# An audio tower kernel: new instruction orders on all engines between x's last chunk and the LSTM

## The edit

VectorE, GpSimd, ScalarE and TensorE each get a new list from the twelfth piece of the pooling on. The first half's rows are projected and normalised between the last four pieces. A layernorm is split: its statistics stand apart from its normalisation, VectorE normalises the even tiles, ScalarE the odd ones (with a bias of minus mean times inverse root that VectorE makes), and the second half's inverse root that VectorE worked out itself goes to GpSimd, as the others. The scales of the feed-forward weights leave the middle part and stand in LSTM steps 0 and 1, their rounding in steps 1 to 3 two pieces at a time. The steps of the rows' quantisation are made on VectorE instead of ScalarE for tiles 0 to 5. On TensorE the projection of the last chunk, the turns and the second half's products are placed between other work, and the last two expert groups stand behind the LSTM's first input product, with four warming matmuls ahead of its loop. Functions that are only cut into parts and called by new names (`tok_rows`, `tok_gain`, `tok_offset`, `exp_keys`, `expert_pair`, `mixed`, `expert_groups` and others) are left out of the diff; their instructions are those of before.

```diff
-        dif = arena[:, 27104:28128].rearrange("p (c r) -> p c r", c=DC)
+        difs = [arena[:, o:o + 1024].rearrange("p (c r) -> p c r", c=DC) for o in (8192, 27104)]
...
+            sp.wait_ge(mix_ready, 6)
...
+            for n in range(12):
+                deviations(n)
             inverse_root(0, GT)
+            position_rows()
+            deviations(12)
+            deviations(13)
+            deviations(14)
+            inverse_root(0, GT)
+            differences(0, 0)
+            differences(0, 1)
+            deviations(15)
+            clear_pads()
+            inverse_root(GT, GT)
+            inverse_root(GT, GT)
+            differences(1, 0)
+            differences(1, 1)
+            experts_low(0)
+            experts_low(1)
+            experts_low(2)
+            experts_low(3)
+            pool.wait_ge(bias_high, 1)
+            pool.tensor_tensor(bias_parts[:, 1], rows[0:1, 3, :], bias_parts[:, 0].bitcast(F32), ALU.subtract
+                               ).then_inc(bias_low, 1)
+            inverse_root(0, GT)
+            low_rows(0)
+            for n in range(16):
+                add_scaled(n)
+            inverse_root(GT, GT)
+            for n in range(16, 26):
+                add_scaled(n)
             low_rows(1)
+            for n in range(26, GT * E):
+                add_scaled(n)
+            inverse_root(0, GT)
+            inverse_root(GT, 2)
+            inverse_root(GT + 2, 2)
...
-            weights_unit(0)
-            weights_unit(1)
-            weights_round(0)
-            inverse_root(GT, 2)
-            weights_round(1)
-            weights_unit(2)
-            inverse_root(GT + 2, 2)
             for t in range(T):
                 if t >= 4 and t % 2 == 0:
                     inverse_root(t // 2 - 2, 1)
-                if t + 2 < WP:
+                if t == 0:
+                    weights_unit(0)
+                    weights_unit(1)
+                elif t < 4:
+                    weights_round(2 * t - 2)
+                    weights_unit(2 * t)
+                    weights_round(2 * t - 1)
+                    if t < 3:
+                        weights_unit(2 * t + 1)
+                elif t + 2 < WP:
...
+            norms = [0]
+            def odd_rows(j0, n):
+                norms[0] += 1
+                e.wait_ge(norm_scales, norms[0])
+                for j in range(j0 + 1, j0 + n, 2):
+                    e.activation(xn[:, j], h[:, j], ACT.Identity, bias=rs[:, 3, j:j + 1], scale=rs[:, 1, j:j + 1]
+                                 ).then_inc(normed, 1)
...
+            def high_rows(g):
+                e.wait_ge(xt2_ready, g + 1)
+                if g:
+                    e.wait_ge(expert_ready, GT * E // 2 * g)
+                    e.wait_ge(x_split, g)
+                e.activation(x_parts[0], xt[:, :, g * GR:(g + 1) * GR], ACT.Identity).then_inc(x_high, 1)
...
+            for n in range(12):
+                if n % 4 == 0 and n:
+                    keep_conv(n // 4 - 1)
+                squares(n)
+                if n % 4 == 1 and n > 4:
+                    deviation(n // 4 - 1)
+            keep_conv(2)
+            squares(12)
+            squares(13)
+            deviation(2)
+            odd_rows(0, GT)
+            squares(14)
+            evacuate_xtp(0)
+            evacuate_xtp(1)
+            keep_conv(3)
+            squares(15)
+            decay()
+            exp_keys(0)
+            deviation(3)
+            exp_gates(0)
+            odd_rows(GT, GT)
+            evacuate_xtp(2)
+            evacuate_xtp(3)
+            experts_top(0)
+            experts_top(1)
+            experts_top(2)
+            experts_top(3)
+            bias_row()
+            exp_keys(1)
+            odd_rows(0, GT)
+            exp_gates(1)
+            keep_rows(0)
+            high_rows(0)
+            exp_logits(0)
+            keep_gates(0)
+            for m in range(9):
+                scale_pair(m)
+            odd_rows(GT, GT)
+            for m in range(9, 13):
+                scale_pair(m)
+            keep_rows(1)
+            for m in range(13, 16):
+                scale_pair(m)
+            high_rows(1)
+            exp_logits(1)
+            keep_gates(1)
+            odd_rows(0, GT)
+            odd_rows(GT, 2)
+            keep_third(0)
+            odd_rows(GT + 2, 2)
+            keep_third(1)
...
-                if t >= 5 and t % 2:
-                    row_magnitudes((t - 5) // 2)
...
-            def rsqrt(j0, n):
-                v, y, t = rs[:, 0, j0:j0 + n], rs[:, 1, j0:j0 + n], rs[:, 2, j0:j0 + n]
-                link(e.tensor_scalar(v, mv[:, j0:j0 + n, 1], EPS, None, ALU.add))
-                link(e.tensor_scalar(t.bitcast(I32), v.bitcast(I32), 1, None, ALU.logical_shift_right))
-                link(e.tensor_scalar(y.bitcast(I32), t.bitcast(I32), -1.0, RSQRT_SEED, ALU.mult, ALU.add))
-                for _ in range(3):
-                    link(e.tensor_tensor(t, y, y, ALU.mult))
-                    link(e.scalar_tensor_tensor(t, t, -0.5, v, ALU.mult, ALU.mult))
-                    link(e.scalar_tensor_tensor(y, t, 1.5, y, ALU.add, ALU.mult))
-            def normalize(dst, src, j):
-                return e.tensor_scalar(dst, src, mv[:, j, 0:1], rs[:, 1, j:j + 1], ALU.subtract, ALU.mult)
-            def layernorm(dst, src, j0, n, done, own=False):
-                if own:
-                    stats(src, j0, n)
-                    rsqrt(j0, n)
-                else:
-                    stats(src, j0, n, variance_ready)
-                    inverse_root()
-                for j in range(j0, j0 + n):
-                    normalize(dst(j), src(j), j).then_inc(done, 1)
+            def normalize(src, j0, n, done):
+                inverse_root()
+                e.scalar_tensor_tensor(rs[:, 3, j0:j0 + n], mv[:, j0:j0 + n, 0], -1.0, rs[:, 1, j0:j0 + n], ALU.mult,
+                                       ALU.mult).then_inc(norm_scales, 1)
+                for j in range(j0, j0 + n, 2):
+                    e.tensor_scalar(xn[:, j], src(j), mv[:, j, 0:1], rs[:, 1, j:j + 1], ALU.subtract, ALU.mult
+                                    ).then_inc(done, 1)
...
+            def mix(g, i):
+                if g == 0:
+                    e.wait_ge(ss_ready, 12 + (i > 0))
+                if i == 0:
+                    e.wait_ge(dif_ready, 2 * g + 2)
                 if g:
-                    e.wait_ge(kvr_ready, 3 * g)
-                e.wait_ge(dif_ready, 2 * g + 2)
-                for i, m in enumerate((xk, xv, xr)):
-                    for cc in range(DC):
-                        e.scalar_tensor_tensor(m[:, cc], dif[:, cc], cols[:, 3 + i, cc:cc + 1],
-                                               xtp[:, cc, g * GR:(g + 1) * GR], ALU.mult, ALU.add).then_inc(mix_ready, 1)
+                    e.wait_ge(kvr_ready, i + 1)
+                for cc in range(DC):
+                    e.scalar_tensor_tensor((xk, xv, xr)[i][:, cc], difs[g][:, cc], cols[:, 3 + i, cc:cc + 1],
+                                           xtp[:, cc, g * GR:(g + 1) * GR], ALU.mult, ALU.add).then_inc(mix_ready, 1)
...
-            mixes(0)
-            tok_rest(1)
+            for n in range(12):
+                sums_maxima(n)
+                if n >= 2:
+                    square_sums(n - 2)
+            tok_rows(range(0, 4))
+            row_stats(0)
+            sums_maxima(12)
+            square_sums(10)
+            sums_maxima(13)
+            tok_gain(0)
+            sums_maxima(14)
+            tok_offset(0)
+            row_stats(0)
+            square_sums(11)
+            first_norm(0)
+            sums_maxima(15)
+            square_sums(12)
+            square_sums(13)
+            mix(0, 0)
+            square_sums(14)
+            mix(0, 1)
+            square_sums(15)
+            mix(0, 2)
             weighted_values(0)
-            states(0)
-            mixes(1)
+            states(0, 0)
+            tok_rows(range(4, 8))
+            row_stats(1)
+            tok_gain(1)
+            tok_offset(1)
+            row_stats(1)
+            states(0, GS // 2)
+            first_norm(1)
             denominator(0)
+            numerator(0)
+            invert(0)
             quotient(0)
-            weights_scales(0)
-            after_wo(0)
+            first_state()
+            mix(1, 0)
+            add_rows(0)
+            mix(1, 1)
+            row_stats(0)
+            mix(1, 2)
+            second_norm(0)
             weighted_values(1)
-            softmax(0)
-            states(1)
+            states(1, 0)
+            states(1, GS // 2)
+            logits(0)
+            gates(0)
             denominator(1)
+            numerator(1)
             expert_bias(0)
+            invert(1)
             quotient(1)
-            weights_scales(1)
-            after_wo(1)
-            e.wait_ge(scaled_used, GT * E)
-            third_norm(0, GT)
-            softmax(1)
-            expert_sums(1, (0,))
+            add_rows(1)
```

(179 more changed lines are left out.)

247 lines of the change are left out of this document (107 added, 140 removed).

## The computation

```python
def tok(x, ...):                      # 16 positions -> 1 row
    blocks = x.reshape(64, 16, 16, 256)
    conv_out = einsum('bnkd,odk->bno', blocks, conv_w) + conv_b
    std_pool = sqrt(((blocks - mean) ** 2).sum(2) / 15);  max_pool = blocks.max(2)
    h = concat([conv_out, std_pool, max_pool]) @ proj_w.T + proj_b
    return layernorm(h) * ln_g + ln_b + pos_table[:16]

def rwkv(x, ...):                     # xx is x one step earlier
    k, v, r = ((x * mix + xx * (1 - mix)) @ W.T for each of k, v, r)
    a, b = ew * a + exp(k) * v, ew * b + exp(k)          # scan over the steps
    return (sigmoid(r) * (eu * exp(k) * v + a) / (eu * exp(k) + b)) @ Wo.T

def moe(x, ...):                      # 8 experts, each 256x256
    g = softmax(x @ gate_w + gate_b); w = g * (g >= 0.1); w = w / w.sum()
    return sum(w[:, e:e+1] * (x @ expert_w[e] + expert_b[e]) for e in range(8))

def slstm(x, ...):                    # two layers, 16 steps, then projection, gelu, skip, layernorm
def fp4_ffn(x, ...):                  # blocks of 16 quantised to fp4, of rows and of weights; inner 704

h = tok(x)
h = h + rwkv(layernorm(h)); h = h + moe(layernorm(h))
h = h + slstm(layernorm(h)); h = h + fp4_ffn(h)
```

## The kernel as it stood

| | |
|---|---|
| time before, median of 3 runs | 521.13 us (518.4 to 521.75) |
| the profiled execution's own time | 518.48 us |
| span of its profile | 516.7 us |
| TensorE matmul busy | 459.5 us (89%), 1936 instructions |
| VectorE busy | 390.7 us (76%), 702 instructions |
| ScalarE busy | 182.8 us (35%), 376 instructions |
| GpSimd busy | 203.9 us (39%), 198 instructions |
| chain that ended last | PE 45%, DVE 33%, ACT 9%, DMA 5%, issue 4%, POOL 3% |

### Its profile

The page is one execution under the profiler, slowest core; times in us unless marked ns, Lnnn a source line. Parts: engine busy times, 40 slices in busy tenths (PEclk is TensorE's granted clock), DMA queues, the critical chain, the costliest instruction groups (busy, mean ns, idle before and its releaser), DMA issues.

```text
span 516.7 us, 5617 instructions
## 1 busy us (share of the span) xinstructions
PE 459.5 (89%) x1936; PEld 295.7 (57%) x1936; DVE 390.7 (76%) x702; ACT 182.8 (35%) x376; POOL 203.9 (39%) x198
## 2 busy tenths in 40 slices
PE   5999999999889698995998689999988899599997
PEld 4778888888744255764776223333323333388774
DVE  2489999699858995999678376876878576567882
ACT  0123433232311311244100235566464556443431
POOL 0445555257330272088502333324324321245552
PEclk9999999999989898899689899999999799889999
DMA  8999998660293000001000000000000000000000
GB/s 320 424 421 423 421 419 312 250 245 1 67 434 155 0 3 0 0 1 41 0 2 0 0 0 2 1 1 0 2 1 1 1 0 2 0 1 10 11 31 31
DMA packets 8141, 52.09 MB, mean 101 GB/s; under 512 B 937, under 2 KB 1969, under 8 KB 2993
## 3 DMA queue, kind: packets, MB, share of 16 engines
q1 hardware_dynamic: 8112, 51.74, 24.9%
HBM read 50.69 MB, written 1.05 MB: 100 GB/s over the span
## 4 chain that ended last, share of the span: by engine, by line
PE 45%; DVE 33%; ACT 9%; DMA 5%; issue 4%; POOL 3%; SPq 1%; DVEq 0%; POOLq 0%
PE ps L1381 17%; PE ps L1528 6%; PE ps L1610 5%; PE ps L1345 5%; DMA arena<-in_x 5%; PE ps L1643 4%; PE ps L1444 3%; DVE arena L1051 3%; DVE bst L895 2%; DVE pooled L1183 2%; DVE arena L1031 2%; POOL rs L400 2%; ACT L727 2%; DVE xn L925 2%; DVE h L1112 2%
## 5 line engine op out<-in xcount | busy, mean ns | idle before, releaser
L1381 PE MATMUL ps<-arena 128*128 128x256 f32 x512 | 114.9, 387 | 8.3 <-DMA arena<-in_x 8.3
L1381 PEld LDWEIGHTS ps<-arena 128*128 128x128 f32 x512 | 99.0, 194 | 23.3 <-DMA arena<-in_x 9.5
L408 POOL TENSOR_TENSOR arena<-arena,pooled 128x2048 f32<-128x2048 f32 x16 | 58.9, 3684 | 64.5 <-DVE pooled L982 64.5
L625 ACT ACTIVATE arena<-arena 128x2048 f32<-128x2048 f32 x16 | 30.6, 1912 | 88.9 <-POOL arena L408 88.9
L1528 PE MATMUL ps<-arena,h0T 128*64 128x512 f32 x248 | 60.0, 606 | 1.1 <-ACT h0T L714 0.9
L977 DVE TENSOR_REDUCE pooled<-arena 128x128 f32<-128x2048 f32 x16 | 36.5, 2280 | 19.1 <-DMA arena<-in_xg 19.1
L1444 PE MATMUL ps<-high,x_high_low 128*128 128x512 f32 x128 | 40.3, 430 | 1.5 <-DVE h L1112 1.4
L980 DVE TENSOR_REDUCE pooled<-arena 128x128 f32<-128x2048 f32 x16 | 36.5, 2278 | 4.2 <-PE ps L1345 4.2
L989 DVE TENSOR_REDUCE pooled<-arena 128x128 f32<-128x2048 f32 x16 | 36.4, 2280 | 1.4 <-ACT arena L625 1.4
L1528 PE MATMUL ps<-arena,pooled 128*64 128x512 f32 x120 | 30.3, 628 | 7.0 <-ACT pooled L720 7.0
L1610 PE MATMUL ps<-gu_parts,xq_parts 128*128 128x512 f32 (+1 forms) x144 | 34.9, 392 | 0.0
(11 more groups left out here) (175 smaller groups left out, 795.4 us busy)
## 6 DMA issues: line engine op xcount, KB each, us to landing
arena<-in_xg SPq DMA_DIRECT2D x16, 1024.0 KB, 15.6
arena<-in_x SPq DMA_DIRECT2D x15, 1024.0 KB, 13.7
arena<-in_lstm_w SPq DMA_DIRECT2D x1, 4096.0 KB, 22.5
arena<-in_convw SPq DMA_DIRECT2D x3, 1024.0 KB, 17.0
arena<-in_experts SPq DMA_DIRECT2D x1, 2048.0 KB, 9.0
arena<-in_w_gu SPq DMA_DIRECT2D x1, 1408.0 KB, 11.7
params<-in_params SPq DMA_DIRECT2D x1, 1038.0 KB, 25.2
arena<-in_convw SPq DMA_DIRECT2D x2, 512.0 KB, 6.1
```

Source lines behind the costliest of these rows:

```text
L408: pool.tensor_tensor(xg[n % XG], xg[n % XG], bc(mean[:, c % 2, cc * CR + r0:cc * CR + r0 + P].unsqueeze(2), [P, P, BS]), ALU.subtract).the ...
L625: e.activation(xg[n % XG], xg[n % XG], ACT.Square).then_inc(sq_ready, 1)
L1381: ins = e.matmul(ps[:, 2 * (c % 2) + o, 0:CR], convw[:, k, cc, o * P:(o + 1) * P], xin[:, k // 4, k % 4, cc], start=(k == 0 and cc == 0), ...
```

## Expected

VectorE's list was taken to bound the kernel from the pooling's last pieces to the LSTM, then TensorE and VectorE alternately. Minus 6.5, minus 1.5, plus 4.5, or about 3.5 to 4.5 us gained: 517 us, range 507 to 527.

## On the chip

Slower: a run takes 1.9% more time than it did.

| | before | after |
|---|---|---|
| device time, median | 520.7 us (518.4 to 521.75, 4 runs) | 530.35 us (529.21 to 531.03, 4 runs) |
| span of the profile | 516.7 us | 529.2 us |
| VectorE busy | 390.7 us | 401.0 us |
| TensorE busy | 459.5 us | 459.8 us |

The change made the kernel slower: the ratio after to before is 1.0189, with a 95% interval of 1.015 to 1.0229. 517 us had been forecast, with 507 to 527 us as the range.

The account below looks back on a forecast made before the run.

Parts of the forecast that it names:

- VectorE waits for the projection with less done ahead of it, about 2 us lost.: Front of the change: the 4.2 us gap on VectorE moves before piece 12, about 2 us lost.
- GpSimd's position rows stand ahead of deviations 12 to 15, the first norm's root comes near 134 us, VectorE idles some 4 us.: Front: position rows' data lands near 116.6 us; 4.5 us for them, 3.7 us per deviation, delay the first norm's root.
- It idles again, some 6 us, for the second product, behind the last chunk's projection.: Front: VectorE idles some 6 us for the second product, now behind the last chunk's projection and its square root.
- The first output product comes 1 to 2 us earlier.: End of the front: old norm chains of both halves fall into waits; first output product 1 to 2 us earlier.
- The middle gives back 5 us or so, the scales, the hand-made root and half of each normalisation.: Middle: these leave the path, limited by GpSimd's 32 additions; the LSTM should start 6 to 7 us earlier.
- The warming matmuls save 1.5 us.: At the LSTM's start: the warming matmuls save about 1.5 us of a 4.88 us gap.
- One scale pass fits its gap, the other and three double roundings cost 4.5 us.: LSTM: one scale pass fits the 4.88 us gap; the rest lengthens steps 1 to 3 by about 4.5 us.
- The two extra instructions per quantised tile replace waits of like length.: Quantised tiles: the two extra instructions per tile replace waits of like length; no term in the sum.
- The strongest way to slower: GpSimd's late deviations and the root-projection-products chain cost more, all scale passes appear in the loop: 528 us; slower by over 1% 0.22.

## Afterwards

### Why the prediction was wrong

**Main cause.** The change lost its time in three places, all matters of order. The forecast knew of all three; it missed the holding in the first, counted half of the second and sized the third nearly right. First, it put short VectorE work between the last pieces of the pooling, where GpSimd's long instructions hold it. The four instructions that apply the first layernorm's gain take 1.7 us alone and took 12.79 us (116.41 to 129.2 us) while GpSimd ran three instructions from 116.65 to 128.92 us, and the four that add its offset took 5.09 us instead of 1.67. Moving the gain pass into GpSimd's idle time made the same instructions take 1.67 us; with two of GpSimd's deviations ahead of its position rows (one instruction of 4.6 us) as well, the kernel fell from 530.35 to 523.47 us. Second, it put weight-scale passes into LSTM steps 0 and 1, where all engines wait for one another. Moved alone into waits of the part before the LSTM, they gave back 6.1 us between the LSTM's first gates and the fourth state. Third, TensorE's second product of the first half stood behind the projection of the last chunk; moved ahead of it alone, it gave back about 6.1 us. With all of these moved together the kernel took 510.67 us, under the 520.6 of the kernel before in the same comparison. So with these orders mended the change is a gain, and as they stood they made the whole a loss.

Step by step:

- *"VectorE waits for the projection with less done ahead of it, about 2 us lost."* Right in kind: the wait there is 5.72 us instead of 4.20.
- *"GpSimd's position rows stand ahead of deviations 12 to 15, the first norm's root comes near 134 us, VectorE idles some 4 us."* This step failed. The late rows were seen (they start at 116.65 us), but were counted only as a delay of GpSimd's own results. VectorE did not idle; its instructions were held, 11.1 us in the gain pass and 3.4 us in the offset pass, and the root ended at 142.2 us. The kernel before showed the effect in its own rows: a mean scaling of 0.22 us took 3.60 us (117.64 to 121.2) beside the position rows (116.64 to 121.2). The forecast named no cost for the gain and offset passes in their new place, as if they kept their undisturbed 1.7 us beside these long instructions.
- *"It idles again, some 6 us, for the second product, behind the last chunk's projection."* Right in kind and short: 8.85 us. With the product ahead of the projection the wait was 2.02 us and about 6.1 us came back.
- *"The first output product comes 1 to 2 us earlier."* It came 12.3 us later. Beside the holding at the front, VectorE was by the trace also held in the quotient (2.58 us, 1.52 in the second half) and the copy of the state (2.43 us against 0.29 before), while GpSimd ran the four parts of the experts' subtraction in one row from 192.3 to 202.5 us. And the output product itself took 6.71 us instead of 3.72: TensorE's granted clock was 0.53 from 200 to 207 us, close to its lower level of 1.2 GHz, after it had sat idle for 4.68 us waiting for the quotient; in the kernel before it was 1.00 there (2.4 GHz), with TensorE busy all through the 3 us before. These 3.0 us are a term that the forecast did not have. No run tries it alone; with all these orders mended the product still took 6.22 us.
- *"The middle gives back 5 us or so, the scales, the hand-made root and half of each normalisation."* From the first output product to the LSTM's first gates the changed kernel took 89.0 us, the kernel before 91.6. So 2.6 us came back where about 5 had been expected. The scales had not been on the path: in the kernel before each pass filled a wait for TensorE's output product. From the end of the second half's quotient to the addition of its product it took 3.8 us before, with a pass of scales in between (228.75 to 232.56 us), and 3.8 us after, with none (241.28 to 245.10 us). The normalisation was priced at 3.56 us, which was itself a held pass, beside GpSimd's additions (235.43 to 247.31 us); the same pass took 1.38 us at 146.04 us. And VectorE now waits 7.91 us for the second half's logits, which wait for the TensorE and ScalarE work ahead of them, so a part of the shorter root and normalisation turned into that wait; a pass of scales put into it shortened it from 7.91 to 3.81 us and moved nothing behind it.
- *"The warming matmuls save 1.5 us."* They did not: the time from layer 0's first state to its second is 8.73 us, 8.44 before. The four matmuls ran until 303.7 us while the state was ready at 301.6 us, and what the faster products gave back (5.4 us instead of 7.1) was spent in waiting for them. No run leaves the four out.
- *"One scale pass fits its gap, the other and three double roundings cost 4.5 us."* The first did fit: VectorE still waited 2.50 us behind it. The second and the roundings cost 9.5 us from the second to the fifth state. Their 5.7 us on VectorE (310.2 to 315.9 us) stand ahead of layer 1's gates; ScalarE's copy of layer 0's state stands behind the activations of those gates in ScalarE's list; and TensorE, which waits for that copy, idled 5.09 us. The delay hit three engines, not VectorE alone.
- *"The two extra instructions per quantised tile replace waits of like length."* Wrong in the other direction. The wait was indeed like in length, but on ScalarE the steps had held back the gelu's two table loads (1.28 us each) by about 2 us, and these held the state. Two LSTM steps took 18.5 us instead of 19.6. With the steps back on ScalarE the kernel took 537.74 us, so this part was worth 7.4 us and hid as much of the losses.

The strongest way to slower was named with its mechanism (the late deviations, the chain of the second product, the scales all in the loop) at 528 us and a chance of 0.22; the outcome lies 2.4 us beyond it.

That VectorE is held by GpSimd in this way agrees with the Trainium skill, "SBUF — State Buffer", section "Who interferes with whom": an instruction of VectorE with two inputs in SBUF contends with a GpSimd instruction that reads SBUF, and the one that starts second blocks fully; copies and tensor_scalar contend in their two-port modes, and on this chip reductions never do. The traces here show all three: the gain pass (12.79 against 1.67 us), the scaling (3.41 against 0.22 us), the reductions (2.27 us in both).

### What to carry to other kernels

Before short VectorE instructions are moved, lay GpSimd's timeline beside the new place: in these traces passes with two inputs in SBUF, scalings and copies kept their undisturbed duration only where GpSimd idled, reductions kept it everywhere, and one stall of that kind in the old trace is the warning. Work moved into a loop of four engines that hand on to one another costs what it delays at the last of them, so ask which copy or activation stands behind it in each engine's own list. Judge the parts of a large reordering one by one: here one part worth 7.4 us and three orders that cost 19 us were hidden in one slower number. Work that stands right ahead of a short wait for another engine is free where it is: a pass of 3.6 us followed by a wait of 0.24 us gave nothing back when it left.

### What the runs showed of the hardware that was not expected

Where GpSimd's instructions follow each other without a gap, VectorE gets one held instruction through for each of them, not all that wait. The four gain instructions of the changed kernel start at 116.41, 116.81, 121.48 and 125.30 us, that is 0.16, 0.25 and 0.24 us behind the starts of GpSimd's instructions (116.65, 121.23, 125.06 us) for the last three, and the last three take 4.74, 3.90 and 3.90 us, one GpSimd instruction each. By the same count a pass of four short instructions could cost up to four long ones; that is worked out from these rows, and no run shows more than three.

How many of them get in ahead decides the cost, and so a difference of 0.2 us between two engines moves the kernel: with 0.24 us between the starts the pass took 12.79 us, and so it did with 0.27 us (the rows' quantisation steps back on ScalarE); with 0.42 us (weight scales moved) and 0.38 us (TensorE's second product moved) it took 9.37 us, 3.4 us less. The kernel with the second product moved spread from 518.44 to 528.62 us over ten runs; that this is the reason was not tried.
